# A mixer's pass: first weights split in the pass in front, a third raw buffer, and another order of growth, sums and x times dt

**Profile.** One profiled execution on the slowest core, in us unless ns is written; L12 is line 12 of the kernel. 1 busy time (PEld: TensorE's weight loads), 2 busy tenths in 40 slices (PEclk: granted clock), 3 DMA queues, 4 the chain that ended last, 5 costly groups with the idle time before them and its releaser, 6 DMA issues. The chain is left out here.

```text
span 3451.4 us, 51967 instructions
## 1 busy us (share of the span) xinstructions
PE 3061.3 (89%) x16052; PEld 2448.5 (71%) x16052; DVE 1910.7 (55%) x3124; ACT 1614.1 (47%) x3108; POOL 1247.4 (36%) x972
## 2 busy tenths in 40 slices
PE   6999999999797789889889889889889889889798
PEld 5888888888675567767767667767667667667586
DVE  5666666566433365465565565565565565565551
ACT  3566555555221545545445445445445445445220
POOL 3243433332122344344343344343343344343221
PEclk9999999999898899989989999999999999999899
DMA  1000000000110211111111111111111111111011
GB/s 61 31 30 30 30 18 23 20 31 1 49 47 10 63 43 38 57 41 41 54 41 43 47 46 45 51 43 44 46 43 50 42 47 50 44 44 44 31 47 45
DMA packets 72708, 139.14 MB, mean 40 GB/s; under 512 B 13280, under 2 KB 14560, under 8 KB 71456
## 3 DMA queue, kind: packets, MB, share of 16 engines
q1 hardware_dynamic: 72480, 136.30, 13.0%
HBM read 133.37 MB, written 2.10 MB: 39 GB/s over the span
## 5 line engine op out<-in xcount | busy, mean ns | idle before, releaser
L1022 POOL TENSOR_TENSOR mx_w_lo<-mx_raw,mx_w_hi 128x512 fp32r<-128x512 f32 x288 | 369.6, 1286 | 669.9 <-ACT mx_w_hi L1098 669.7
L1010 POOL TENSOR_TENSOR mx_u_lo<-mx_u,mx_u_hi 128x512 fp32r<-128x512 f32 x130 | 166.1, 1278 | 267.7 <-ACT mx_u_hi L1083 266.4
L1513 DVE TENSOR_TENSOR mx_pairs<-mx_A,mx_cb 128x512 f32<-128x512 f32 x256 | 165.0, 686 | 148.8 <-ACT mx_A L1163 129.2
L1478 DVE SCALAR_TENSOR_TENSOR mx_acc<-mx_A,mx_conv_s,mx_acc 128x511 f32<-128x511 f32 (+2 forms) x192 | 143.6, 748 | 179.0 <-ACT mx_acc L1117 174.5
L1098 ACT ACTIVATE mx_w_hi<-mx_raw 128x512 fp32r<-128x512 f32 x288 | 178.2, 625 | 136.7 <-DMA mx_raw<-in_w_mix 136.2
L1163 ACT ACTIVATE mx_A<-mx_A 128x512 f32<-128x512 f32 x256 | 137.4, 581 | 224.0 <-PE mx_A L1350 224.0
L366 POOL TENSOR_TENSOR at_by_cos<-at_by_cos,at_by_sin 128x512 f32<-128x512 f32 x80 | 103.4, 1293 | 353.0 <-DVE at_by_sin L509 353.0
L91 PE MATMUL mx_O<-mx_o_hi,mx_u_lo 128*128 128x512 f32 x520 | 224.7, 432 | 0.0
L1478 DVE SCALAR_TENSOR_TENSOR mx_acc<-mx_Y,mx_conv_s,mx_acc 128x511 f32<-128x511 f32 (+2 forms) x192 | 143.5, 747 | 128.4 <-ACT mx_acc L1117 123.9
L91 PE MATMUL mx_A<-keep_xT_hi,mx_w_lo 128*128 128x512 f32 x384 | 176.8, 460 | 38.0 <-POOL mx_w_lo L1022 32.1
L92 PE MATMUL mx_O<-mx_o_lo,mx_u_hi 128*128 128x512 f32 x520 | 207.1, 398 | 0.0
(11 more groups left out here) (234 smaller groups left out, 8876.1 us busy)
## 6 DMA issues: line engine op xcount, KB each, us to landing
mx_raw<-in_w_mix SPq DMA_DIRECT2D x352, 256.0 KB, 2.6
rope_stage<-in_w_qkv SPq DMA_DIRECT2D x8, 1536.0 KB, 6.4
f_raw<-in_L_gu SPq DMA_DIRECT2D x20, 512.0 KB, 3.3
rope_stage<-in_w_o SPq DMA_DIRECT2D x8, 1024.0 KB, 5.3
f_d_raw<-in_L_d SPq DMA_DIRECT2D x20, 256.0 KB, 2.9
tables_signs<-mx_parts SPq DMA_DIRECT2D x192, 4.0 KB, 1.7
keep_resid<-in_x SPq DMA_DIRECT2D x1, 2048.0 KB, 8.5
out<-keep_resid SPq DMA_DIRECT2D x1, 2048.0 KB, 7.3
```

Of the source, the lines that this page charges most:

```text
L1010: pool.tensor_tensor(u_lo[:, m], u[:, m], u_hi[:, m].bitcast(F32), ALU.subtract)\
L1022: pool.tensor_tensor(w_lo[:, n % WS], raw[:, load_no(w.b, "w", n) % 2], w_hi[:, n % WS].bitcast(F32), ALU.subtract).then_inc(q["w_lo"], 1)
L1478: dve.scalar_tensor_tensor(acc[:, ci % 2, t:], bank_of(n)[:, 0:SEQ - t], conv_s[:, ci, 3 - t:4 - t], acc[:, ci % 2, t:], ALU.mult, ALU.add)\
L1513: dve.tensor_tensor(pairs[:, n % PS], A[n % 2][:].rearrange("p (h t) -> p h t", h=4), cb[:, (n // QUADS) % 2].unsqueeze(1).to_broadcast([P ...
```

**Old kernel.**

- time, median of 3 (lowest to highest): 3447.38 us (3441.25 to 3466.14)
- profiled execution, its span: 3453.13 us, 3451.4 us
- PE busy: 3061.3 us (89%)
- DVE busy: 1910.7 us (55%)
- ACT busy: 1614.1 us (47%)
- POOL busy: 1247.4 us (36%)
- mean granted TensorE clock: 0.936

**Computes.**

```python
proj = x @ in_proj_w.T                    # 512 -> gate 8192, x 8192, B 1024, C 1024, dt 128
xBC = silu(causal_conv4(xBC) + conv_b)
dt = softplus(dt + dt_bias);  cum = cumsum(dt * A)      # within a chunk of tokens
scores = (C_i . B_j) * exp(cum_i - cum_j) * dt_j        # j <= i, for each of 128 heads
y = scores @ x                                          # inside the chunk
  + (C * exp(cum)) @ state                              # from the chunks before ("growth")
  + D * x
state = exp(cum_last) * state + (dt * exp(cum_last - cum) * B).T @ x
g = y * silu(gate)
g = g * rsqrt(mean(g * g over a group of 1024) + eps) * norm_w
x = x + g @ out_w.T
```

**Change tried.**

- Weights 0 to 2 of a pass are loaded and split at the end of the pass in front (for the first pass, ahead of the loop). There are three raw buffers, not two, and the first six, not four, output weights are split during the projections.
- At a pass's start the transposes of cum come after projection 1 and the square sums of the last chunk after projection 3. Each half of the output product has a projection in front of it.
- VectorE multiplies x by dt ahead of the convolution taps of the same step.
- The growth of chunk c is made in chunk c, behind the first products of the chunk, not at the end of chunk c - 1; ScalarE's squares are separated from the split of u, and the output product of a chunk is in three parts (4, 2 and 2 tiles).
- VectorE sums both halves of the squares after the chunk's first two weighings and adds the output to the residual at the end of the chunk.

```diff
+    RAWS = 3
...
-        raw = s.sb("raw", [P, 2, KT, P])
+        raw = s.sb("raw", [P, RAWS, KT, P])
-        EARLY_OUT = 4
+        EARLY_OUT = 6
...
@@ TensorE
             def square_sums(w, j):
                 if j:
                     w.need("cb_done", j + 1)
                 else:
-                    w.gone("cb_done")
+                    w.need("part", 1)
+                    w.need("remain", 1)
...
-                    elif n % QUADS < 2:
+                    elif c and n % QUADS >= 2:
                         w.need("g_done", 2 * (c - 1) + n % 2 + 1)
...
                 for n in range(NPROJ - 1):
                     project(n)
                     if n == 1:
-                        square_sums(w, 0)
-                    if n == 2:
                         w.need("tab", 2)
-                        w.need("mean", 1)
+                        w.gone("mean")
+                        w.gone("cb_done")
                         for c in range(NC):
                             mm = pe.transpose(T[0:96, toks(c)], cum_s[:, c].rearrange("p r h -> p (r h)"), ident[:])
                         mm.then_inc(q["cumT"], 1)
-                        out(w, 0, 0)
-                        out(w, 0, 1)
+                    if n == 2:
+                        out(w, 0, 0, MT // 2)
+                    if n == 3:
+                        square_sums(w, 0)
+                        out(w, 0, MT // 2, MT)
                     if n in TURN_AT:
                         turn(TURN_AT[n])
...
+                for c in range(1, NC):
                     n = QUADS * c
-                    if c:
-                        from_state(c, 0)
-                        from_state(c, 1)
-                        exponents(n)
-                        exponents(n + 1)
-                        out(w, c, 0)
+                    exponents(n)
+                    exponents(n + 1)
+                    from_state(c, 0)
+                    from_state(c, 1)
+                    out(w, c, 0, 4)
                     within(n)
                     within(n + 1)
+                    growths(c, 0)
+                    growths(c, 1)
+                    out(w, c, 4, 6)
                     exponents(n + 2)
                     exponents(n + 3)
                     if c < NC - 1:
                         new_state(c, 0)
                         new_state(c, 1)
-                    if c:
-                        square_sums(w, c)
-                        out(w, c, 1)
+                    square_sums(w, c)
+                    out(w, c, 6, MT)
                     within(n + 2)
                     within(n + 3)
                     if c < NC - 1:
-                        growths(c + 1, 0)
-                        growths(c + 1, 1)
                         c_dot_b(c + 1)
...
@@ VectorE
                 for n in range(5, NPROJ - 1):
+                    if TURN_AT.get(n):
+                        scaled_x(TURN_AT[n] - 1)
                     if n in X_AT:
                         taps(conv_no(n), n)
                     if n == 5:
                         add_out(w, 0)
-                    if TURN_AT.get(n):
-                        scaled_x(TURN_AT[n] - 1)
...
+                for c in range(1, NC):
                     n = QUADS * c
-                    if c:
-                        sum_squares(w, c, 0)
-                        grow(c, 0)
-                        grow(c, 1)
                     weigh(n)
                     weigh(n + 1)
+                    sum_squares(w, c, 0)
+                    sum_squares(w, c, 1)
+                    grow(c, 0)
+                    grow(c, 1)
                     weigh(n + 2)
                     weigh(n + 3)
...
+                    mean(w, c)
                     sum_y(c, 0)
                     gated(c, 0)
-                    if c:
-                        add_out(w, c)
                     sum_y(c, 1)
                     gated(c, 1)
+                    add_out(w, c)
...
@@ ScalarE, end of a pass (GpSimd makes the low parts likewise, the first one ahead of the last root)
+                for n in range(WS):
+                    next_weights(n)
```

More of the change, by code:

```diff
@@ L861, in mixer, with splits_out, raw_of @@
         q = {n: s.sem(n) for n in [*PER, *PER_GROUP]}
-        raw_in = [s.sem(f"raw{i}") for i in range(2)]
+        raw_in = [s.sem(f"raw{i}") for i in range(RAWS)]
         rows_in = [s.sem(f"rows{i}") for i in range(2)]
+        def splits_out(n):
+            return (n - 5) // 2 if n >= 5 and n % 2 and (n - 5) // 2 < EARLY_OUT else None
         def loads_of(b):
-            order = [("w", n) for n in range(WS)]
+            order = []
             for n in range(NPROJ):
                 if n + WS < NPROJ:
-                    order.append(("w", n + WS))
+                    order.append((b, "w", n + WS))
                 if b == 0 and splits_out(n) is not None:
[L873 to L885, removed]
+                    order.append((b, "o", splits_out(n)))
+            order += [(b, "o", m) for m in range(EARLY_OUT, MT)] * (b == 0)
+            return order + [(b, "next", n) for n in range(WS)]
+        loads = loads_of(0) + loads_of(1)
+        PER_RAW = [len(loads[i::RAWS]) for i in range(RAWS)]
+        def raw_of(b, kind, n):
+            return loads.index((b, kind, n)) % RAWS
         class Step:
@@ L911, in loaded, with steps @@
             def loaded(self, kind, n):
[L912 to L915 removed]
+                no = loads.index((self.b, kind, n))
+                self.eng.wait_ge(raw_in[no % RAWS], 16 * PER_RAW[no % RAWS] * self.g + 16 * (no // RAWS + 2))
+        def steps(eng, counted, body, last_stage=None, first_stage=None):
             for n in counted.split():
                 eng.sem_inc(q[n], PER[n] if n in PER else PER_GROUP[n])
+            if first_stage:
+                first_stage()
             with eng.Fori(0, GROUPS) as g:
@@ L980, in flat_rows, with free @@
                                      parts[32 * r:32 * r + GH, toks(c)]).then_inc(rows_in[c % 2], 16)
-                for i, (kind, n) in enumerate(loads[w.b]):
+                def free(no):
+                    before = no - RAWS if no >= RAWS else max(range(no, len(loads), RAWS))
+                    last_b, last, k = loads[before]
+                    this_pass = no >= RAWS and last_b == w.b
+                    if last == "o":
+                        w.need("o_lo", k + 1)
+                    elif last == "w" and this_pass:
+                        w.need("w_lo", k + 1)
+                    elif last == "next" and not this_pass:
+                        w.need("w_lo", k + 1)
+                    else:
+                        assert last == "w" and no >= RAWS
+                        w.gone("w_lo", k + 1)
+                for no, (b, kind, n) in enumerate(loads):
+                    if b != w.b:
+                        continue
                     if (kind, n) == ("w", 12):
@@ L985, in step @@
                         flat_rows(1)
[L987 to L999, removed]
+                    free(no)
+                    row = w.g * TILES + n
+                    if kind == "o":
+                        row = row + NPROJ
+                    elif kind == "next" and b == 1:
+                        row = row + TILES
+                    sp.dma_start(raw[:, no % RAWS], w_mix[bass.ds(row * P, P), :, :]).then_inc(raw_in[no % RAWS], 16)
                 flat_rows(2)
                 flat_rows(3)
+            for n in range(WS):
+                at = raw_of(1, "next", n)
+                sp.dma_start(raw[:, at], w_mix[n * P:(n + 1) * P, :, :]).then_inc(raw_in[at], 16)
             steps(sp, "", step)
@@ L1017, in root, with low_weights @@
                 pool.tensor_tensor(rstd[:], mean_square[:], half_pow[:, 0:1], ALU.pow).then_inc(q["rstd"], 1)
+            def low_weights(n, at):
+                pool.tensor_tensor(w_lo[:, n % WS], raw[:, at], w_hi[:, n % WS].bitcast(F32), ALU.subtract)\
+                    .then_inc(q["w_lo"], 1)
             def step(w):
@@ L1021, in weights, with next_weights @@
                     w.need("w_hi", n + 1)
-                    pool.tensor_tensor(w_lo[:, n % WS], raw[:, load_no(w.b, "w", n) % 2],
-                                       w_hi[:, n % WS].bitcast(F32), ALU.subtract).then_inc(q["w_lo"], 1)
+                    low_weights(n, raw_of(w.b, "w", n))
+                def next_weights(n):
+                    w.need("w_hi", NPROJ + n + 1)
+                    low_weights(n, raw_of(w.b, "next", n))
                 def late_x(c):
@@ L1040, in with_skip @@
                     pool.tensor_tensor(grown[:, m], grown[:, m], skipT[:, m, toks(c)], ALU.add).then_inc(q["z_done"], 1)
-                for n in range(NPROJ):
+                low(w, 0, 0)
+                low(w, 0, 1)
+                for n in range(WS, NPROJ):
                     weights(n)
-                    if n in (1, 2):
-                        low(w, 0, n - 1)
-                    if n == 4:
+                    if n == 6:
```

(193 more changed lines are left out.)

21 lines of the change are left out of this document (11 added, 10 removed).

**Effect.** New time over old: 0.9066, so faster.

The changed kernel takes 3128.80 us (median of 4 runs, 3127.32 to 3136.22) against 3451.49 us: ratio 0.9066, 95% interval 0.9029 to 0.9104, so 323 us less. The execution that was profiled is the slowest of the four (3136.22 us, mean granted clock 0.974; the others 0.977 and 0.978), so its times lie some 7 us above the median's.

The account below looks back on a forecast made before the run. TensorE was taken to bound the mixer, so only idle time and slow clock could be won: 168 us of waits plus 60 of half clock, 228, less 8 for new waits, giving 3227 us, range 3160 to 3320.

Parts of the forecast that it names:

- the half clock: Slow clock behind TensorE's long waits in the mixer: estimated 6 us a pass, 96 in all, 60 counted as won.
- what of the waits goes: TensorE's idle waits in the mixer: four terms together win back 168 us, before 8 given back for new waits.
- x times dt: Transposes in the mixer find their bank free, as the product precedes VectorE's 2.3 us of taps: 80 of 97 us won.
- Growth: New chunk's exponents no longer wait for it; chain past chunk 0's end into the output product remains: 32 of 49 us won.
- Square sums: At pass starts, two more projections of about 2.7 us each cover TensorE's 3.3 us wait: 50 us won.
- Pass starts: Weights split in advance still meet a loop boundary costing ScalarE and VectorE over 2 us: 6 of 23 us won.
- New waits: VectorE's output add closes the chunk just before the next output product needs the bank: 8 us given back.
- The strongest way to slower: VectorE's tail, longer ScalarE chain stall TensorE in 48 later chunks: 264 us, time 3490 us; slower by over 1% 0.04.

**Why the prediction was right in direction and too small in size.**

The main cause of the gain is the one that was named: TensorE, the bound, hardly stands in the mixer any more, and pays much less half clock behind its stands. Its idle time in the mixer fell from 252.0 to 47.6 us and its busy time by 114.6 us for the same matmuls; together that is 319 us, and the profiled span fell by 317. Three parts of the change, put together into the kernel before without the rest (third raw buffer, x times dt ahead of the taps, six output weights split early), bring 212 of the 323 us; with the square sums alone put back to their old place the change loses 85 us. Two sizes were wrong.

**The step that missed most: the half clock.** The prediction put it at 6 us a pass, 96 in all, and took 60. The busy time fell by 115 us. The granted clock of a stretch of 260 us in the mixer rose from 0.92 to 0.98. The estimate itself was 19 us low, and it was then discounted by more than a third although nearly every long wait inside the passes went. The clock of 0.92 could have priced it: over 260 us it stands for an estimated 21 us lost in two passes, ten a pass and not six. That the clock belongs to the waits is shown by two kernels: with the square sums alone put back, 16 waits of 3.1 us in the mean returned and busy time rose by 28.5 us, 1.8 us for each; with x times dt alone put back, 32 waits of 1.0 us returned and busy time rose by 0.9 us. But half clock does not follow every long wait, as the prediction assumed: the pause at the loop boundary has it in the change (clock 0.51 behind 2.95 us), and with the growth back in the chunk in front it has none (1.00 behind 2.98 us), which goes with 16.9 us less busy time there. The Trainium skill, "TensorE: Matmul & The Clock Gate", section "HAM oscillation — how this bites in real kernels", tells of a kernel in which every wait for a transfer sends TensorE back to half clock, again and again. Our traces agree for the wait for the square sums before the change, with 0.52 of the full clock behind it, a mean near the lower of the two levels; they do not for the boundary pauses at clock 1.00 just named.

**The second: what of the waits goes.** The terms were 80 us for x times dt, 50 for square sums, 32 for the growth, 6 at pass starts, less 8 for new waits: 160 net. Measured: 96.4, 57.2, 60.4 and 3.1 gone, 12.7 new in front of the output product: 204. Part of the gap is the sample: ten passes scaled to 16 gave 49 us for the growth and 53 for the square sums, where the whole mixer has 60.4 and 57.2.

- *x times dt.* Right that the wait would go, incomplete as to why. It was explained by the taps of the convolution that stood ahead on VectorE. Put back alone, that order costs 39 us and 33.2 us of waiting, not 96. A third raw buffer alone leaves 69.7 us of it; third buffer, order and six early output weights together leave 0.9. ScalarE stood 212 us in its instruction order for weights with two buffers, and 8.1 us after the change; that this made x times dt late too is shown by the third buffer alone, which took 26.7 us off its wait. How much of the 69.7 us goes by the early output weights and how much by the order was not tried apart.
- *Growth.* The prediction credited the growth's new place and the six early output weights, and kept 17 us for the chain through state and gate into the output product. The whole 60.4 us went, and of the 12.7 us now in front of the output product 5.4 are one wait behind the last pass, so 7.3 are left where 17 were kept. One of the two reasons was wrong, for the place is worth nothing: with the growth back in the chunk in front the kernel took 3114.3 us, no more than the change. The six early output weights are worth 40 us in the change and 56 us with the growth back in front. With four, ScalarE splits four in chunk 0, not two, and waits there for their loads; then TensorE waits 35.9 us for the growth in its old place, or 41.6 us in front of the output product with the growth in the new place, and the time is 3169.8 or 3168.6 us. The third buffer alone left 54.3 us of the growth's wait; what took the rest of the 60.4 us away was not tried apart.
- *Square sums.* Right: put back alone they cost 85 us, of which 49.2 are waiting.
- *Pass starts.* Right that the split in advance could not help much: the pauses at the seven loop boundaries were 20.3 us before and are 20.0 after, and nearly all of the 3.1 us gone is one wait at the mixer's start. After the change the first low weight of a pass is ready at 2015.97 us of the trace and the first matmul that uses it starts at 2019.03, behind 2.95 us of idle TensorE, at the boundary of the loop over groups. Splitting at the pass's own start took 3137.3 us. The Trainium skill, "Runtime: NRT & Kernel Launch", section "Instruction fetch mechanics", says that a taken branch to code outside the fetched window stalls instruction fetch. The pause at group boundaries, and none at the boundary between two passes of one body, agrees with it; no run removed the loop, so this cause is not shown here.
- *New waits.* The feared one, VectorE's add at the end of a chunk holding the bank of the next output product, does not show among TensorE's waits at all. The strongest way to slower did not come.

The parts do not add up one by one. Taken back singly, x times dt costs 39 us, the square sums 85, two early output weights 40, and the third buffer with its loads in advance 87 (against a kernel that has three buffers and splits the first weights at the pass's own start), in all 251 of 323 us. Put in singly, the third buffer brings 48; with x times dt first and six early weights, 212. A wait with two late causes is shortened only to the second one, so a part can be worth less alone. Between those three parts (3243.1 us) and the change without its new place of the square sums (3214.3 us) lie 29 us, for the new orders of output product, squares, growth and split together; they were not taken apart.

**What to carry to other kernels.**

When the bounding engine waits for an operation, look for everything that makes that operation late, above all an in-order engine that stands for a load ahead of it: with a second cause left, the first fix shows little. Price a wait on TensorE at its idle time and at the slow matmuls behind it (for the square sums, waits of 3.1 us in the mean, that was more than half of the idle time again), and do not discount that a second time if the wait goes. Look at the granted clock behind each kind of wait first, as two pauses of one length can differ in it. Work that is needed late but sits early in a shared queue (here the last four output weights) can be what a distant wait is made of; try where it sits before moving the operation that waits.

**What the runs showed of the hardware that was not expected.**

- 32 waits of 1.0 us left TensorE's busy time where it was (2947.6 against 2946.7 us); 16 waits of 3.1 us in the mean cost 28.5 us of busy time.
- The same pause of about 2.9 us at a loop boundary had half clock behind it in some kernels and none in another. Stretches of TensorE alone, the six microseconds behind one pause in the kernel before and, in the kernel after, a pause and the six microseconds behind it (us, busy, granted clock, DMA share, GB/s):

```profile
1923.30:1929.27 5.97, 5.97 (x19) 0.71 0.38 92
```

```profile
2016.00:2019.03 3.03, 0.08 (x2) 0.84 0.07 19
2019.03:2025.00 5.97, 5.97 (x14) 0.51 0.46 135
```

In the kernel before, the matmuls from 1924.00 to 1926.56 us took 0.63 us each, as at half clock (0.39 us at full). With the growth back in the chunk in front, the clock behind a pause of 2.98 us is 1.00, and it is 1.00 over the whole stretch from 1250 to 2750 us, which holds seven boundary pauses of 2.6 to 3.2 us. What decides it is not shown.
